# A fused attention and mixture-of-experts block: row-maximum sets 64 instead of 128 ahead of the exponentials

## The diff under test

The sets run 64 ahead of the exponentials. The prologue computes the 64 sets of the first half of the queries of both batches of pair 0. In turn i the slots 0 to 63 hold the sets of the second half of the queries of pair i, and the slots 64 to 127 those of the first half of pair i + 1, so that the last turn has sets in its first 64 slots. The buffers of the sets' operands go by batch, not by half. Both batches of the next pair are prepared in the turn before, at slots 26 to 38 and 58 to 71; the preparation of a third batch leaves the prologue. In front, GpSimd makes the high part of the queries of batch 1 before the rest of the split of batch 0, and the loads and stores move to other slots.

```diff
+LAG = 64
+    def windows(slot, i):
+        n = i + slot // LAG
+        return (n, slot // 32 % 2, 1 - slot // LAG) if n < NP else None
...
-        return 4 if nxt and abs(slot // 32 - slot // 8 % 4) <= 1 else 2
+        return 4 if (nxt or slot < LAG) and abs(slot // 32 - slot // 8 % 4) <= 1 else 2
...
-            lq = Qb[t // 2][:, :, :, 16 * (t % 2) + b].rearrange("p e h -> p (e h)")
-            le = Qn[k // 32][:, :, :, k % 32].rearrange("p e h -> p (e h)")
+            lq = Qb[b2][:, :, :, k].rearrange("p e h -> p (e h)")
+            le = Qn[b2][:, :, :, k].rearrange("p e h -> p (e h)")
...
         # TensorE, a turn
-                if nxt:
-                    wait_for_bank(pe, ("row max", slot), i, prev, nxt, nxt2)
-                    natural(i + 1, slot // 64, slot % 64, bank("row max", slot), abs(slot // 32 - slot // 8 % 4) > 1)
+                if windows(slot, i):
+                    wait_for_bank(pe, ("row max", slot), i)
+                    natural(*windows(slot, i), slot % 32, bank("row max", slot), abs(slot // 32 - slot // 8 % 4) > 1)
...
         # TensorE, the prologue
-        for k in range(128):
-            if k == 2:
+        for k in range(LAG):
+            if k == 10:
                 late_weights()
...
-            if k in PROLOGUE_PE[0]:
-                prologue(0, 1, PROLOGUE_PE[0][k], pv[0])
-            if k in PROLOGUE_PE[1]:
-                prologue(1, 0, PROLOGUE_PE[1][k], pv[1])
-        pe.wait_ge(s["mx_done"], 128)
+            if k in PROLOGUE_PE:
+                prologue(0, 1, PROLOGUE_PE[k], pv[0])
+        pe.wait_ge(s["mx_done"], LAG)
...
         # ScalarE, the prologue
-        for step in range(2):
+        for step in range(7):
             prep(0, 1, step, pv[0])
+        by_head(0, 1, 0, range(H))
         by_head(0, 0, 1, range(H))
-        for step in range(2, 7):
-            prep(0, 1, step, pv[0])
-        for half in range(2):
-            by_head(0, 1, half, range(H))
-        for step in range(7):
-            prep(1, 0, step, pv[1])
-        by_head(1, 0, 0, range(H))
...
         # GpSimd, the prologue
+        root(0, 1)
         pool.wait_ge(s["qb_dve"], 1)
+        split_low(0)
+        pool.memset(vst[:, :, :, :, HD:HD + 1].rearrange("p a b c o -> p (a b) (c o)"), 1.0).then_inc(z, 1)
         zeros(QC[1])
-        pool.memset(vst[:, :, :, :, HD:HD + 1].rearrange("p a b c o -> p (a b) (c o)"), 1.0).then_inc(z, 1)
+        pool.wait_ge(s["q_ev"], 2)
+        pool.tensor_copy(qp[1][:], qf[:].rearrange("p (t e b) -> p e t b", t=NT, e=NE8)).then_inc(s["qsplit"], 1)
+        split_rest(0, 0, low=False)
         for e in range(E):
             pool.memset(iota_e[:, e:e + 1], float(e - E)).then_inc(z, 1)
         zeros(zrow)
-        root(0, 1)
-        split_rest(0, 0)
-        split_high(0, 1)
-        root(1, 0)
+        pool.wait_ge(s["qs_st"], 48)
+        pool.sem_inc(s["pool_passed"], 1)
+        pool.tensor_copy(qs[:, 0, :], qf[:]).then_inc(s["qsplit"], 1)
+        pool.wait_ge(s["qsplit"], 5)
         split_rest(0, 1)
         for j in range(NT):
             pool.memset(KC[j][:].rearrange("p a b c d -> p (a b c d)").bitcast(F32), TWICE_MAXROW).then_inc(s["kc_zeroed"], 1)
-        split(1, 0)
...
         # SyncE, the end of the prologue, and a turn
         load_kv(0, 0)
         load_kv(0, 1)
+        store_max(2)
+        load_q(0, 0)
...
-                    if slot == 100:
+                    if slot == 115:
                         load_q(i + 1, 0)
...
-PREPARE_PE = {10: 0, 15: 1, 16: 2, 21: 3}
+PREPARE_PE = ({26: 0, 31: 1, 32: 2, 38: 3}, {58: 0, 63: 1, 64: 2, 71: 3})
-PROLOGUE_PE = ({4: 0, 12: 1, 18: 2, 30: 3}, {68: 0, 72: 1, 80: 2, 90: 3})
-PROLOGUE_DVE = ({2: 2, 33: 3}, {20: 0, 21: 1, 62: 2, 93: 3})
+PROLOGUE_PE = {4: 0, 7: 1, 8: 2, 16: 3}
+PROLOGUE_DVE = {2: 2, 18: 3}
-SCATTER_AT = (34, 98)
-SCATTER_STEP = (4, 2)
+SCATTER_AT = (21, 98)
+SCATTER_STEP = (3, 2)
```

More of the change, by code:

```diff
@@ L325, in attention_phase @@
         for half in range(2):
-            if slot - 64 * half in PREPARE_PE:
-                shared.append(("prepare", half, PREPARE_PE[slot - 64 * half]))
+            if slot in PREPARE_PE[half]:
+                shared.append(("prepare", half, PREPARE_PE[half][slot]))
         for half in range(2):
@@ L342, in finishing, with wait_for_bank @@
         return found
-    def wait_for_bank(pe, job, i, prev, nxt, nxt2):
-        n, turns_back = place[job] - 2, 0
+    def wait_for_bank(pe, job, i):
+        n, turn = place[job] - 2, i
         while True:
             if n < 0:
-                if isinstance(i, int) and i == 0:
+                if turn == 0:
                     return
[L351 to L356, removed]
+                n, turn = n + len(shared), turn - 1
+            what = shared[n]
+            if what[0] == "row max" and (what[1] < LAG or turn < NP - 1):
+                pe.wait_ge(s["mx_done"], SLOTS * turn + LAG + what[1] + 1)
                 return
-            if what[0] == "prepare" and (nxt2 if what[1] else nxt):
-                c = 2 * turn + (4 if what[1] else 3)
-                pe.wait_ge(s[("xnT_rdy", "q_ev", "k_read", "v_ev")[what[2]]], c + 1)
+            if what[0] == "prepare" and turn < NP - 1:
+                pe.wait_ge(s[("xnT_rdy", "q_ev", "k_read", "v_ev")[what[2]]], 2 * (turn + 1) + what[1] + 1)
                 return
-            if what[0] == "finish" and (prev or what[1] == 0):
+            if what[0] == "finish" and (turn > 0 or what[1] == 0):
                 c = 2 * turn - what[1]
@@ L467, in store_qn @@
             c = 2 * n + b2
-            sp.wait_ge(s["qsplit"], 3 * c + 2)
+            sp.wait_ge(s["qsplit"], 3 * c + (1 if c == 1 else 2))
             sp.dma_start(qn_d[bass.ds(c * P, P)], qp[b2][:].rearrange("p e t b -> p (e t b)")).then_inc(s["qn_st"], 16)
@@ L480, in load_qn @@
             sp.sem_inc(s["sp_passed"], 1)
-            at_least(sp, "nat_ps", 64 * (c - 1) + 32 * (half + 1))
+            at_least(sp, "nat_ps", 32 * (4 * n + 2 * half + b2 - 1))
             sp.sem_inc(s["sp_passed"], 1)
@@ L485, in load_qn @@
                 row = HD * e
-                sp.dma_start(Qn[half][row:row + HD, e, :, :], src[e, :, :, 32 * half:32 * half + 32]).then_inc(qn_ld[half], 16)
+                sp.dma_start(Qn[b2][row:row + HD, e, :, :], src[e, :, :, 32 * half:32 * half + 32]).then_inc(qn_ld[b2], 16)
         def store_kv(n, b2):
@@ L496, in store_kv, with store_max @@
                          vst[:].rearrange("p t v h n -> p t (v h n)")).then_inc(s["vs_st"], 16)
-        def store_max(n, b2, t):
-            group = NT * (2 * n + b2) + t
+        def store_max(group):
+            n, b2, t = group // 8, group // 2 % 2, group // 4 % 2 * 2 + group % 2
             sp.wait_ge(s["ms_done"], group + 1)
@@ L505, in store_max @@
             for part in range(2):
-                sp.dma_start(dst[ROWS_TERM + part, t], ms[:, part, 16 * t:16 * t + 16]).then_inc(s["ms_st"], 16)
+                sp.dma_start(dst[ROWS_TERM + part, t], ms[:, part, 16 * (group % 4):16 * (group % 4) + 16]).then_inc(s["ms_st"], 16)
         def load_q(n, t):
@@ L517, in load_q @@
                 sp.sem_inc(s["sp_passed"], 1)
-            sp.wait_ge(s["ms_st"], 32 * (NT * (2 * n + 1) + t + 1))
+            sp.wait_ge(s["ms_st"], 32 * (8 * n + t // 2 * 4 + 2 + t % 2 + 1))
             sp.sem_inc(s["sp_passed"], 1)
@@ L604, in turn @@
             for slot in range(SLOTS):
+                if slot % 16 == 1 and (slot <= LAG + 1 or nxt):
+                    store_max(8 * i + 3 + slot // 16)
                 if slot == 1:
-                    if prev:
-                        store_max(i, 1, NT - 1)
                     load_q(i, 1)
                     load_kv(i, 2)
-                if slot in (33, 65):
-                    load_q(i, slot // 32 + 1)
+                if slot in (51, 67):
+                    load_q(i, slot // 16 - 1)
+                if slot == 3:
+                    load_qn(i, 1, 1)
                 if slot == 9:
@@ L616, in turn @@
                     store_o(i, t) if t >= 0 else store_o(i - 1, NT - 1)
-                if nxt2 and slot in (2, 60):
-                    load_x(i + 2, slot // 60)
                 if nxt:
[L620 to L625, removed]
-                        load_qn(i + 1, 0, 1)
[L627 to L630, removed]
-                    if slot == 100:
+                    if slot in (2, 24):
+                        load_x(i + 1, slot // 24)
+                    if slot in (34, 66):
+                        store_qn(i + 1, slot // 64)
+                        store_q(i + 1, slot // 64)
+                    if slot in (37, 69):
+                        load_qn(i + 1, slot // 64, 0)
+                    if slot in (50, 83):
+                        store_kv(i + 1, slot // 64)
+                    if slot == 98:
+                        load_qn(i + 1, 0, 1)
+                    if slot == 115:
                         load_q(i + 1, 0)
-                    if slot == 113:
```

(140 more changed lines are left out.)

## The computation

```python
content = jnp.einsum('bhqd,bhkd->bhqk', q, k)
relative = jnp.einsum('bhqd,qkd->bhqk', q, rpk)
scores = (content + relative) / jnp.sqrt(jnp.float32(hd))
w = jax.nn.softmax(scores, axis=-1)
out = jnp.einsum('bhqk,bhkd->bhqd', w, v) + jnp.einsum('bhqk,qkd->bhqd', w, rpv)
...
x = x + _layernorm(_L0_attn_ref(_layernorm(x), ...))
x = x + _layernorm(_L0_ffn_ref(_layernorm(x), ...))
```

## Baseline

| | |
|---|---|
| time, median of three | 1678.26 us |
| profiled execution: its time, its span | 1672.32 us, 1670.6 us |
| TensorE matmul busy | 1536.8 us (92%) |
| VectorE busy | 1224.5 us (73%) |
| ScalarE busy | 1110.9 us (66%) |
| GpSimd busy | 468.3 us (28%) |
| chain that ended last | TensorE 70%, VectorE 18%, issue 4% |

### Profiler output for the unedited kernel

How to read it: one execution, slowest core, us unless ns; L and a number is a source line. 1 busy time by engine, 2 the same in 40 slices (tenths; PEclk the granted TensorE clock), 3 DMA queues, 4 the chain that set the end, 5 groups by cost and what they waited for, 6 DMA issues and landing times.

```text
span 1670.6 us, 67801 instructions
## 1 busy us (share of the span) xinstructions
PE 1536.8 (92%) x28642; PEld 1188.4 (71%) x28642; DVE 1224.5 (73%) x3459; ACT 1110.9 (66%) x2053; POOL 468.3 (28%) x585
## 2 busy tenths in 40 slices
PE   5889899999999999999999999999999989889982
PEld 3347777777777777777777877787777766559882
DVE  7995568787878787878787878778775344626885
ACT  4437677776777677768776877687766764328771
POOL 4522020313131313130313031403010112663556
PEclk9999999999999999999999999999999999989996
DMA  3477865775464455445545563546335734235541
GB/s 91 138 195 209 178 149 125 184 162 157 100 168 82 127 116 151 84 137 113 152 75 152 105 162 57 154 99 164 48 71 108 218 86 107 83 96 140 160 140 36
DMA packets 489136, 212.10 MB, mean 127 GB/s; under 512 B 330663, under 2 KB 462436, under 8 KB 488832
## 3 DMA queue, kind: packets, MB, share of 16 engines
q1 hardware_dynamic: 474112, 165.74, 43.4%
q0 software_dynamic: 14720, 42.03, 7.3%
HBM read 105.73 MB, written 102.85 MB: 125 GB/s over the span
## 4 chain that ended last, share of the span: by engine, by line
PE 70%; DVE 18%; issue 4%; SPq 2%; ACT 2%; another core or an unknown queue 1%; DMA 1%; POOL 0%; ACTq 0%; DVEq 0%; POOLq 0%
PE pv L867 12%; PE mix L822 10%; DVE mx L1380 10%; PE sc L845 8%; PE rel L874 7%; PE sc L847 6%; PE mix L824 6%; PE sc L839 4%; PE sc L1029 3%; PE sc L965 2%; PE rel L975 2%; PE pv L966 2%; PE pv L1036 1%; DVE oS L1408 1%
## 5 line engine op out<-in xcount | busy, mean ns | idle before, releaser
L1121 ACT ACTIVATE w<-sc,escale 128x512 f32<-128x512 f32 x1024 | 686.2, 689 | 334.1 <-PE sc L847 184.6
L1380 DVE TENSOR_REDUCE mx<-mix 128x1 f32<-128x512 f32 x960 | 642.3, 682 | 225.4 <-PE mix L824 216.2
L822 PE MATMUL mix<-WE 128*32 128x512 f16 (+1 forms) x1968 | 388.9, 392 | 31.4 <-DVE mx L1380 21.0
L867 PE MATMUL pv<-w,shared_part 128*9 128x128 f32 x8192 | 373.7, 273 | 4.4 <-issue 4.2
L824 PE MATMUL mix<-Wn,WE 128*32 128x384 f16 (+3 forms) x1968 | 298.4, 305 | 2.8 <-issue 2.8
L845 PEld LDWEIGHTS sc<-shared_part,Wt 96*128 96x128 f16 x5120 | 222.8, 97 | 84.8 <-issue 30.3
L874 PE MATMUL rel<-w,shared_part 128*32 128x128 f32 x5120 | 260.1, 273 | 2.4 <-issue 2.4
L845 PE MATMUL sc<-shared_part,Wt 96*128 96x64 f16 x5120 | 258.4, 192 | 3.9 <-DVE mx L1380 1.8
L867 PEld LDWEIGHTS pv<-w,shared_part 128*9 128x9 f32 x8192 | 206.3, 90 | 77.6 <-issue 48.2
L847 PE MATMUL sc<-shared_part 104*128 104x128 f16 x2560 | 248.0, 218 | 0.0
L1106 ACT ACTIVATE WE<-qp,hmask 128x256 f16<-128x256 f16 x500 | 215.6, 499 | 23.5 <-PE sc L824 23.5
(11 more groups left out here) (263 smaller groups left out, 1925.9 us busy)
## 6 DMA issues: line engine op xcount, KB each, us to landing
qm_d<-ks POOLq DMA_DIRECT2D x48, 512.0 KB, 4.7
shared_part<-qm_d SPq DMA_DIRECT2D x32, 768.0 KB
kt_d<-ks SPq DMA_DIRECT2D x48, 256.0 KB
shared_part<-kt_d SPq DMA_DIRECT2D x128, 96.0 KB
xs_d<-zrow SPq DMA_DIRECT2D x5, 2056.0 KB, 11.7
vs_d<-vst SPq DMA_DIRECT2D x16, 576.0 KB
shared_part<-vs_d SPq DMA_DIRECT2D x32, 288.0 KB
orl_d<-rel_s SPq DMA_DIRECT2D x512, 8.0 KB
```

Of the source, the lines that this page charges most:

```text
L822: nc.tensor.matmul(nat[rows, :], lq[:, rows], kn[b2][:, KEYS_AT[t]:KEYS_AT[t] + S], start=True, stop=False, skip_group_check=True)
L867: mm = nc.tensor.matmul(pv[b2][32 * g:32 * g + 9, P * hh:P * hh + P], VC[j][:, b2, 0 if near else 1, h, :], wt[:, :, b2, h, :], start=(j = ...
L1121: nc.scalar.activation(weights, products, ACT.Exp, scale=escale[:, 0:1]).then_inc(s["exp_done"], 1)
L1380: nc.vector.tensor_reduce(mx[:, k:k + 1], nat[:], AX.X, ALU.max).then_inc(s["mx_done"], 1)
```

## Forecast, written ahead of the run

VectorE's row maxima were taken to bound the prologue, TensorE the slots of the turns. First scores 24 us earlier against 20 us added in the turns gave -4 us: 1674 us, between 1659 and 1689 us.

## On the chip

The kernel now needs 3.6% more time.

The changed kernel takes 1737.18 us (median) against 1678.00 us: the ratio is 1.0356, interval 1.0338 to 1.0374, so it is 3.6% slower. The prediction was 1674 us, and faster. The profiled execution has a span of 1735.4 us against 1670.6 us, 64.8 us more.

| stretch | before, us | after, us | difference |
|---|---|---|---|
| to the first exponential | 118.4 | 103.9 | -14.5 |
| turns 0 to 6 | 1153.2 | 1194.4 | +41.2 |
| last turn | 121.8 | 156.8 | +35.0 |
| from the last exponential to the end | 277.2 | 280.2 | +3.0 |

The account below looks back on a forecast made before the run.

Parts of the forecast that it names:

- The 64 sets leave the prologue: Prologue: 64 sets and one preparation leave, worth 39 us by the sets; after GpSimd's delay first scores come 24 us earlier.
- what stands behind them: Prologue, behind second split and key memset: issue of key loads, last store of maxima and query load, estimated at 12 us.
- The 3.25 us of the forecast: Prologue: the time taken for the last store of maxima, within the 12 us estimated before the first scores.
- 22 us less 4, plus 4, less 2: Last turn: 64 sets 22 us, no preparation -4, grouped value steps -2; turns: one more preparation +4; together 20 us.
- A steady turn stays at 1.27 us a slot: Turns: TensorE bounds a slot at 1.27 us; one more preparation in the turns adds about 4 us.
- The strongest way to the other side: Turns: query loads at slots 115 and 51 land late, TensorE waits 1 us at 15 places: 1689 us; slower had 0.33.

## Afterwards

### Why the prediction was wrong: the turns were taken as unchanged

The change was forecast at 1674 us, 0.2% faster, and measured at 1737.18 us against 1678.00 us. The main cause is that the preparations of the next pair stand at new slots in every turn. With them put back at their old slots (and with them the loads, stores and GpSimd's order that follow them, and one more key buffer), while the sets still ran 64 ahead, the kernel took 1701.61 us, a ratio of 1.0163 instead of 1.0356, and the seven turns 1163.5 us instead of 1194.4 us. Which of the moved steps costs most was not separated. The second cause is the expert load in the last turn: issued 16 slots later, it gave back 1.2% alone. Both together left 0.6%. By the profiles the start gained 9.5 us less than forecast, the seven turns cost 37 us more and the last turn 19 us more.

Point by point:

1. *The 64 sets leave the prologue, and GpSimd's split gives part of that back; 24 us remain.* The direction and the reason were right, the size was off: the first exponential came 14.5 us earlier. TensorE stood at set 16 as forecast (13.8 us), the row maxima ended at 89.3 us against about 87, and GpSimd's splits ended as forecast (52.3 us for the first against about 55, the key memset at 79.5 us against about 82). The mis-sized term is what stands behind them, estimated at 12 us. In the trace it took 23 us from the memset, because the transfers are one chain on SyncE's queue: the store of the values, the key loads' issue to 88.0 us, the store of the maxima with 5.9 us, then the query load with 6.2 us. The 3.25 us of the forecast were those of a store ahead of the key loads; the one issued behind them in the kernel before took 4.94 us.

2. *The sets come back in the last turn and cost 22 us less 4, plus 4, less 2.* The first half of that turn, where they stand, grew by 21.7 us (58.4 to 80.1 us), where 22 less 4 are 18. With the preparations back at their old slots it grew by 18.1 us, although this turn prepares nothing; in the program GpSimd's scatter is the step that stands elsewhere in it, and no run isolates that. With both causes removed the whole last turn grew by 16.6 us, against the 16 that 22 less 4 less 2 make. So this term was read rightly for a kernel without the two collisions; in the changed kernel the last turn grew by 35.0 us.

3. *A steady turn stays at 1.27 us a slot, but for one more preparation.* This is the step that failed. The seven turns grew by 41.2 us, where the forecast had 4. (The 1.27 us were read from a window that lies in part in a turn with one preparation; the steady turns took 1.29 us a slot before and 1.33 after.) The forecast looked for the turn's cost in operations that were added, and there is hardly one; it gave no price to the move of the preparations. With the preparations moved alone on the kernel before, slots 8 to 23 fell from 22.7 to 20.0 us in the mean of turns 1 to 5 and slots 24 to 39 rose from 16.5 to 21.3 us: the same four steps on TensorE, with what moves along on the other engines, cost 2.7 us at their old place and 4.7 us at the new one. The second preparation of a turn cost 3.2 us (slots 72 to 87) and then 5.3 us (slots 56 to 71). A part of this is waiting for the banks that VectorE's row maxima free: 24 us in four turns of the changed kernel against 12 before, 20 with the preparations moved alone, and 14 with the old slots. These four turns grew by 23 us in the changed kernel; the rest is not accounted for. Moved alone, the preparations cost 18 us in the seven turns; taken back on the changed kernel, they gave 31. So the change's other order makes their new place dearer, by a way that no run here isolates. Nor is it settled what makes a slot good: a third set of slots, with the first preparation at slots 34 to 45 and the second back at 74 to 85, was slower still (1761.97 us), with VectorE waiting for GpSimd.

4. *The strongest way to the other side was named as late query loads, 1 us at each of 15 places.* It was the wrong one. The eight slots at a turn's end grew by about 0.9 us in the mean of five turns, and with the old slots back the turns were as long as before with the same query loads at the same slots.

5. *Not in the forecast at all: the load of the expert weights moves from slot 45 to slot 68 of the last turn.* Its space holds operands of the sets, which now last to slot 63. SyncE then spent 17 us on its issue, and the load of the finished attention rows, due at slot 79, stood behind it; TensorE waited 13.3 us. With the expert load issued at slot 84, that wait was 2.7 us and the last turn 142.2 us instead of 156.8 us. SyncE stood 14.42 us in the two issues of the down-projection part of the load, and everything behind it on this queue was issued later. The Trainium skill, "DMA: Bandwidth & Descriptors", section "Two DMAs through the same engine are not ordered", says that descriptors of one queue start in order on an engine; no run here shows that order, as the delay measured here arose in the issue.

6. *The sum, without the two causes.* What is left with both removed is 9 us in the medians and 15.2 us in the profiles. In the profiles the prologue gives 11.5 us, the seven turns cost 10.7 us (one more preparation, and a slower first turn), the last turn 16.6 us, and the end gives 0.6 us. The forecast had 24, 4 and 16 us for the first three. So even without its collisions the change does not pay here: 64 sets cost more in the last turn than the shorter prologue brings.

### What to carry to other kernels

When a change moves work to another place in a full schedule, price the move itself: compare the same stretch with and without that work at both places, since here the same four steps cost 2.7 us at one place and 4.7 us at another. A shared buffer that lives longer also moves every transfer that waits for its space, so look at what then stands behind that transfer on the issuing queue. Work cut from a prologue counts only as far as the rest of the start, here one chain of small transfers, is shorter too.

### What the runs showed of the hardware

The shorter prologue ran at a lower clock. Windows of the changed kernel in the prologue and in its first slots (TensorE's busy time, granted clock, DMA share, GB/s):

```profile
42.00:84.00 42.00, 25.78 (x91) 0.76 0.45 151
84.00:95.00 11.00, 3.57 (x12) 0.82 0.78 190
95.00:103.00 8.00, 0.11 (x3) 0.50 0.73 126
103.00:115.00 12.00, 11.19 (x140) 0.78 0.84 164
```

TensorE stood almost idle from 95 to 103 us and had the lower of its two levels, 1.2 GHz (0.50), and part of the first slots still ran on it (0.78 from 103 to 115 us); the kernel before had 0.96 from 42 to 84 us. The Trainium skill, "TensorE: Matmul & The Clock Gate", section "What's actually happening", says that the array runs at 1.2 GHz by default and at 2.4 GHz only while it is busy; the row at 0.50 agrees. The first eight slots of turn 0 took 10.8 us at 0.80, against 8.5 us at 1.00 before. With the preparations moved alone, behind the old prologue, they took 10.0 us, with 0.83 in the first ten us; so a lower clock at the start does not belong to the shorter prologue alone, and what it cost here is not separated from the work that moved.
